# A fused graph-network layer on one core: each engine's work in another order, output three units behind, four output buffers

## The diff under test

The loops of PE, ACT and DVE call the same pieces of work in another order, and some pieces are cut in two: the opening bias product of a unit (`open_products`) from the rest, the sums and adds of a unit into halves, the square root from the squares before it (`deviation`, `deviation_node`), and the variance of the output from its inverse. The output of a node block now runs over three steps: the residual and the squares one step behind, the inverse and the root two, and the scaling and the store three. The output's buffer `yg` and its small companions go from two to four (all `n % 2` on them become `n % YD`). Some arrays of the setup are laid into `hg` and `yg` instead of having space of their own. The node blocks and the gathers stay as they are.

```diff
--- before
+++ after
+YD = 4
...
-        self.first, self.last = min(0, x_at[0]), max(at) + 2
+        self.first, self.last = min(0, x_at[0]), max(at) + 3
...
-        yg = sb("yg", [P, 2, UT, H])
+        yg = sb("yg", [P, YD, UT, H])
...
+        def lent(t, i):
+            return t[0:U, i, :, :].rearrange("p u n -> p (u n)")
+        src_f, dst_f = lent(hg, 0), lent(hg, 1)
+        in_first = src_f
+        cnt_f, in_final = lent(yg, 0), lent(yg, 1)
...
             for i in STEPS:
                 if i + ahead in plan.x_of:
                     load(plan.x_of[i + ahead])
-                if i - 1 in plan.node_of:
-                    store(plan.node_of[i - 1])
+                if i - 3 in plan.node_of:
+                    store(plan.node_of[i - 3])
             for s in range(YR):
                 mine = [n for n in range(CNT) if n % YR == s]
                 sp.wait_ge(stored[s], 16 * sum(2 if NODES[n][3] and NODES[n][3] // P + 1 < UT else 1 for n in mine))
...
                     s = (UT * k + u) % (ROWS * UT)
                     nc.tensor.transpose(XD[:, u * P:(u + 1) * P], rows[:, s, 1, :], ident[:, :]).then_inc(turned_d, 1)
 
-            def products(k):
+            def open_products(k):
                 if k == 0:
                     pe.wait_ge(w_tabled, 1)
                     pe.wait_ge(centred, 1)
...
                 else:
                     pe.wait_ge(scaled, k)
                 nc.tensor.matmul(Y[:, :], ones3[:, :], bias3[:, 0, :, :].rearrange("p u n -> p (u n)"), start=True, stop=False)
+
+            def products(k):
                 pe.wait_ge(xs_ready, k + 1)
                 pe.wait_ge(xd_ready, k + 1)
                 for u in range(UT):
...
                                                 start=False, stop=u == UT - 1 and j == 1)
                 last.then_inc(y_ready, 1)
 
-            def sums(k):
-                pe.wait_ge(picked, k + 1)
-                pe.wait_ge(em_made, k + 1)
+            def sums(k, half):
+                if half == 0:
+                    pe.wait_ge(picked, k + 1)
+                    pe.wait_ge(em_made, k + 1)
                 if k == 0:
                     pe.wait_ge(cnt_tabled, 1)
                     pe.wait_ge(rel_made, 1)
+                    pe.wait_ge(redo_ready, 1)
                 else:
-                    pe.wait_ge(added, UT * k)
-                for u, t in enumerate(plan.order[k]):
-                    c = 0 if u % 2 == 0 else W[plan.order[k][u - 1]]
-                    last = nc.tensor.matmul(M[u // 2][:, c:c + W[t]], em[:, k % 2, u, :], pick[:, u, 0:W[t]], start=True, stop=True)
-                    if u % 2 == 1:
-                        last.then_inc(m_ready, 1)
+                    pe.wait_ge(added, UT * (k - 1) + 2 * half + 2)
+                a, b = plan.order[k][2 * half:2 * half + 2]
+                nc.tensor.matmul(M[half][:, 0:W[a]], em[:, k % 2, 2 * half, :], pick[:, 2 * half, 0:W[a]], start=True, stop=True)
+                nc.tensor.matmul(M[half][:, W[a]:W[a] + W[b]], em[:, k % 2, 2 * half + 1, :], pick[:, 2 * half + 1, 0:W[b]],
+                                 start=True, stop=True).then_inc(m_ready, 1)
 
             def node_sources(n):
                 pe.wait_ge(x_loaded[n % XR], 16 * (n // XR + 1))
...
                 last.then_inc(n_y, 1)
 
             for i in STEPS:
-                if 0 <= i < U:
-                    sources(i)
-                    targets(i)
                 if i in plan.x_of:
                     node_sources(plan.x_of[i])
-                if i == 0:
-                    pe.wait_ge(counted, 1)
-                    turn(M0, cnt_f, turned_cnt)
+                if 0 <= i < U:
+                    open_products(i)
+                    sources(i)
+                if i - 2 in plan.x_of:
+                    node_logits(plan.x_of[i - 2])
+                if 0 <= i < U:
+                    targets(i)
                 if i == 1:
                     pe.wait_ge(flags_made, 1)
                     pe.wait_ge(rel_made, 1)
                     nc.tensor.matmul(M1[0:1, 0:8], ones_c[:, :], bad[:, :], start=True, stop=True).then_inc(flags_summed, 1)
-                    pe.wait_ge(redo_ready, 1)
                 if 0 <= i - 1 < U:
-                    sums(i - 1)
+                    sums(i - 1, 0)
                 if 0 <= i < U:
                     products(i)
-                if i - 1 in plan.x_of:
-                    node_logits(plan.x_of[i - 1])
+                if i == 0:
+                    pe.wait_ge(counted, 1)
+                    turn(M0, cnt_f, turned_cnt)
+                if 0 <= i - 1 < U:
+                    sums(i - 1, 1)
                 if i in plan.node_of:
                     node_products(plan.node_of[i])
 
...
                 for u in range(UT):
                     nc.scalar.activation(junk[:, 0, u, :], Y[:, u * P:(u + 1) * P], ACT.Square,
                                          accum_out=sumsq[:, k % 2, u:u + 1]).then_inc(squared, 1)
+
+            def deviation(k):
                 act.wait_ge(squared, UT * k + UT)
                 nc.scalar.activation(std[:, k % 2, :], sumsq[:, k % 2, :], ACT.Sqrt, bias=eps_c[:, :], scale=1.0 / H).then_inc(std_ready, 1)
 
...
                 for c in range(UT):
                     nc.scalar.activation(junk[:, 1, c, :], YN[:, c * P:(c + 1) * P], ACT.Square,
                                          accum_out=ss_n[:, n % 2, c:c + 1]).then_inc(n_squared, 1)
+
+            def deviation_node(n):
                 act.wait_ge(n_squared, UT * n + UT)
                 nc.scalar.activation(std_n[:, n % 2, :], ss_n[:, n % 2, :], ACT.Sqrt, bias=eps_c[:, :], scale=1.0 / H).then_inc(n_std, 1)
 
...
             for i in STEPS:
-                here, before = plan.node_of.get(i), plan.node_of.get(i - 1)
+                here, back1, back2, back3 = (plan.node_of.get(i - d) for d in range(4))
                 if 0 <= i < U:
                     evacuate_sources(i)
-                if before is not None:
-                    rectify_node(before)
+                    evacuate_targets(i)
+                if back3 is not None:
+                    norm_out(back3)
+                if back1 is not None:
+                    rectify_node(back1)
                 if 0 <= i < U:
-                    evacuate_targets(i)
-                if i in plan.group_of:
-                    make_gates(plan.group_of[i])
+                    variances(i)
                 if i in plan.x_of:
                     evacuate_nodes(plan.x_of[i])
+                if 0 <= i < U:
+                    deviation(i)
                 if i == 0:
                     act.wait_ge(turned_cnt, 1)
                     nc.scalar.activation(as_tiles(cnt_t), in_tiles(M0), ACT.Copy).then_inc(cnt_tabled, 1)
-                if before is not None:
-                    variances_out(before)
-                if 0 <= i < U:
-                    variances(i)
-                if before is not None:
-                    root_out(before)
+                if back1 is not None:
+                    variances_out(back1)
                 if here is not None:
                     variances_node(here)
+                if i in plan.group_of:
+                    make_gates(plan.group_of[i])
                 if 0 <= i < U:
                     rectify(i)
-                if before is not None:
-                    norm_out(before)
+                if back2 is not None:
+                    root_out(back2)
+                if here is not None:
+                    deviation_node(here)
 
             def message(t):
                 act.wait_ge(g_turned, t + 1)
                     for t, v in zip(range(lo, hi), vals):
                         offs[t] = v
 
-            def adds(k):
-                for u, t in enumerate(plan.order[k]):
-                    c = 0 if u % 2 == 0 else W[plan.order[k][u - 1]]
-                    ring = ring_a if t >= HALF else ring_b
-                    if u % 2 == 0:
-                        dve.wait_ge(m_ready, 2 * k + u // 2 + 1)
-                    if u >= 2:
-                        dve.wait_ge(added, UT * k + u - 1)
-                    here = ring[:, bass.ds(offs[t], W[t])]
-                    nc.vector.tensor_tensor(here, M[u // 2][:, c:c + W[t]], here, ALU.add).then_inc(added, 1)
+            def adds(k, half):
+                dve.wait_ge(m_ready, 2 * k + half + 1)
+                if half:
+                    dve.wait_ge(added, UT * k + 2)
+                a, b = plan.order[k][2 * half:2 * half + 2]
+                here = ring_a[:, bass.ds(offs[a], W[a])]
+                nc.vector.tensor_tensor(here, M[half][:, 0:W[a]], here, ALU.add).then_inc(added, 1)
+                here = ring_b[:, bass.ds(offs[b], W[b])]
+                nc.vector.tensor_tensor(here, M[half][:, W[a]:W[a] + W[b]], here, ALU.add).then_inc(added, 1)
 
             def root(k):
                 dve.wait_ge(std_ready, k + 1)
...
                 g, j = n // GG, n % GG
                 dve.wait_ge(n_h, n + 1)
```

(101 more changed lines are left out.)

## What the kernel has to compute

```python
em = jnp.concatenate([x[src], x[dst]], axis=-1)
em = jax.nn.relu(layer_norm(em @ msg_w + msg_b, msg_g, msg_beta))
em = em * edge_weights[:, None]
msgs = jax.ops.segment_sum(em, dst, num_segments=num_nodes)
counts = jax.ops.segment_sum(jnp.ones((src.shape[0], 1), x.dtype), dst, num_segments=num_nodes)
valid = (counts > 0).astype(x.dtype)
messages = msgs / (counts + 1e-08) * valid
gate = jax.nn.sigmoid(x @ gate_w + gate_b)
combined = jnp.concatenate([x, messages], axis=-1)
h_new = jax.nn.relu(layer_norm(combined @ upd_w + upd_b, upd_g, upd_beta))
y = gate * h_new + (1.0 - gate) * x
out = _layernorm(x + y, axis=-1)
```

## The kernel as it stood

| | |
|---|---|
| time before, median of 3 (lowest to highest) | 1211.53 us (1202.46 to 1211.73) |
| the profiled execution | 1211.85 us, span 1210.0 us |
| busy: PE / PEld | 911.1 (75%) / 795.4 (66%) us |
| busy: DVE / ACT | 899.0 (74%) / 891.2 (74%) us |
| busy: POOL | 770.9 us (64%) |
| chain that ended last | PE 40%, ACT 32%, DVE 13%, issue 10% |
| granted PE clock, mean of the span | 0.937 of full speed |

### Profiler output for the unedited kernel

One profiled execution on the slowest core, in us unless ns is written; L12 is line 12 of the kernel. 1 busy time (PEld: TensorE's weight loads), 2 busy tenths in 40 slices (PEclk: granted clock), 3 DMA queues, 4 the chain that ended last, 5 costly groups with the idle time before them and its releaser, 6 DMA issues.

```text
span 1210.0 us, 22270 instructions
## 1 busy us (share of the span) xinstructions
PE 911.1 (75%) x6230; PEld 795.4 (66%) x6230; DVE 899.0 (74%) x3423; ACT 891.2 (74%) x3579; POOL 770.9 (64%) x798
## 2 busy tenths in 40 slices
PE   1678888878878878878787777877877777877653
PEld 1657777667757767767677666766776767767553
DVE  4746878867866767788788787886778878778743
ACT  1337888877875868888877788786888888878765
POOL 2777777767766757767767677675776776764000
PEclk9979999979987979999999899998999999999876
DMA  2512333423433323323333333332332433332001
GB/s 68 152 53 64 100 97 92 104 77 86 106 82 81 105 75 99 104 80 103 103 77 102 88 101 96 97 103 77 101 102 80 105 101 94 98 92 62 27 27 33
DMA packets 130659, 105.72 MB, mean 87 GB/s; under 512 B 16298, under 2 KB 117504, under 8 KB 130532
## 3 DMA queue, kind: packets, MB, share of 16 engines
q0 software_dynamic: 25088, 51.43, 17.2%
q1 hardware_dynamic: 103840, 52.30, 15.1%
q10 hardware_dynamic: 1604, 0.53, 0.2%
HBM read 78.59 MB, written 25.60 MB: 86 GB/s over the span
## 4 chain that ended last, share of the span: by engine, by line
PE 40%; ACT 32%; DVE 13%; issue 10%; DMA 2%; DVEq 2%; SPq 1%; ACTq 0%
PE psum L522 13%; ACT og L751 10%; PE psum L586 7%; PE psum L570 7%; ACT junk L725 6%; PE psum L557 5%; ACT hg L732 4%; PE psum L536 3%; ACT em L705 3%; DVE yg L1027 3%; ACT xT L691 3%; DVE em L970 2%; PE psum L567 2%; DVE pick L937 2%; DVEq L946 1%
## 5 line engine op out<-in xcount | busy, mean ns | idle before, releaser
L468 POOL DMA_INDIRECT rows<-in_x_dram,src_i x392 | 387.9, 990 | 217.2 <-PE psum L508 104.3
L468 POOL DMA_INDIRECT rows<-in_x_dram,dst_i x392 | 378.4, 965 | 119.8 <-issue 119.8
L522 PE MATMUL psum<-msg_c,xT 128*128 128x128 f32 x1568 | 211.5, 291 | 90.2 <-ACT xT L691 90.2
L536 PE MATMUL psum<-pick,em 128*128 128x292 f32 (+52 forms) x784 | 179.9, 376 | 130.4 <-issue 119.0
L522 PEld LDWEIGHTS psum<-msg_c,xT 128*128 128x128 f32 x1568 | 194.8, 202 | 117.8 <-issue 117.8
L536 PEld LDWEIGHTS psum<-pick,em 128*128 128x128 f32 x784 | 138.2, 206 | 176.5 <-issue 156.4
L739 ACT ACTIVATE junk<-yg,y_neg 128x128 f32<-128x128 f32 x392 | 152.5, 390 | 74.5 <-DVE y_neg L1032 74.5
L725 ACT ACTIVATE junk<-psum 128x128 f32<-128x128 f32 x392 | 102.5, 275 | 91.1 <-PE psum L586 90.7
L751 ACT ACTIVATE og<-yg,y_off,y_rstd 128x128 f32<-128x128 f32 x392 | 160.0, 478 | 0.2 <-DVE y_off L1044 0.2
L1027 DVE SCALAR_TENSOR_TENSOR yg<-hg,gate_n,xg 128x128 f32<-128x128 f32 x392 | 114.7, 349 | 38.9 <-ACT hg L732 38.5
L937 DVE TENSOR_SCALAR pick<-iota_w,rel,wq 128x380 f32<-128x380 f32 (+55 forms) x392 | 128.6, 392 | 0.3
(11 more groups left out here) (137 smaller groups left out, 1516.4 us busy)
## 6 DMA issues: line engine op xcount, KB each, us to landing
xg<-in_x_dram SPq DMA_DIRECT2D x98, 256.0 KB, 3.7
out_dram<-og SPq DMA_DIRECT2D x97, 256.0 KB, 2.3
rows<-in_x_dram,src_i POOLq DMA_INDIRECT x392
rows<-in_x_dram,dst_i POOLq DMA_INDIRECT x392
dst_raw<-in_dst_dram SPq DMA_DIRECT2D x1, 194.0 KB
src_raw<-in_src_dram SPq DMA_DIRECT2D x1, 194.0 KB
w_raw<-in_edge_weight_dram SPq DMA_DIRECT2D x1, 194.0 KB
prev_raw<-in_dst_dram SPq DMA_DIRECT2D x1, 194.0 KB
```

The source lines that it names most:

```text
L468: nc.gpsimd.indirect_dma_start(rows[:, s, j, :], None, x, bass.IndirectOffsetOnAxis(ap=idx[:, t:t + 1], axis=0)).then_inc(gathered[s], 16)
L522: last = nc.tensor.matmul(Y[:, u * P:(u + 1) * P], xT[:, k % 2, j, u * P:(u + 1) * P], msg_c[:, j, :], start=False, stop=u == UT - 1 and j ...
L536: last = nc.tensor.matmul(M[u // 2][:, c:c + W[t]], em[:, k % 2, u, :], pick[:, u, 0:W[t]], start=True, stop=True)
```

## On the chip

| | before | after |
|---|---|---|
| time, median of 4 runs each (lowest to highest) | 1206.99 us (1197.11 to 1211.73) | 1115.43 us (1112.86 to 1116.42) |
| the profiled execution, its span | 1211.85, 1210.0 us | 1112.86, 1111.0 us |
| busy share PE / DVE / ACT / POOL | 75 / 74 / 74 / 64% | 85 / 79 / 79 / 69% |
| granted PE clock, mean of the span | 0.937 | 0.91 |

What follows compares the result with a forecast made beforehand. GpSimd's gathers were taken as the bound: ending at 1031 us, plus 101 us tail, less 20, plus 22 of late releases, plus 1.5 from span to time, gives 1135 us; range 1105 to 1180.

Steps and rivals of the forecast that it cites:

- floor: GpSimd's 784 gathers, 766.3 us busy plus 0.305 us issue each: 1005 us, or 10.3 us for each of 98 units.
- a loop through TensorE, ScalarE and VectorE set the pace: In the kernel before, units took 11.3 us between 600 and 800 us; TensorE released gather buffers late 86 times, 104.3 us.
- the three engines fit under the gathers' 10.3 us a unit: Per unit ScalarE is busy 9.0 us, VectorE 8.9, TensorE 8.9; all fit under 10.3 us if the order lets them overlap.
- Gathers end at 1031 us: Starting at 25.3 us and held by nothing, the gathers end at about 1031 us, where before they ended at about 1109.
- The tail is 101 - 20 = 81 us: After the last gather: 101 us in the kernel before, less an estimated 20 us for two units at 10 us.
- a starved ring: Gather buffers in short supply leave fewer units queued at the ring's end; an estimated 20 us off the tail.
- 22 us of late releases remain: Of 104.3 us that gathers waited for TensorE to release buffers, 22 us stay, since TensorE's clock will still dip.
- The other side: TensorE's node product waits for the second half of adds, behind VectorE's residual: 11.9 us a unit, about 1270 us; slower 0.05.
- average of 11.3 us a unit: Between 600 and 800 us of the kernel before, 142 gathers are 17.75 units of 11.3 us each.
- an order in which no engine waits at once for what it has just asked of another: How the change was described across TensorE, ScalarE and VectorE: it lets their work overlap and removes no work; no separate size.

Runs made afterwards that it cites:

- depth alone: The kernel before with four output buffers, the output's variance, inverse and root two steps behind, scaling and store three, order otherwise unchanged: 1222.29 us, ratio 1.0102.

## Review

### Why the prediction was right

The prediction was 1135 us, and the time is 1115.43 us, within its range of 1105 to 1180 us. It took GpSimd's gathers as a floor that the loop through the other engines would reach, and added the tail and some late releases of gather buffers. What the runs say of each step:

- **Before, a loop through TensorE, ScalarE and VectorE set the pace, and the gathers could go faster.** Right. With half of the gathers taken out of the kernel before, the time stayed (1213.86 us beside 1218.53), and GpSimd only waited longer for buffers, 598.1 us in place of 104.3.
- **After, the three engines fit under the gathers' 10.3 us a unit.** Right. A unit takes 10.09 us on the mean, GpSimd's wait for buffers fell from 104.3 to 13.3 us, and the chain of the kernel after is gathers and the 0.30 us between them for long stretches (600 to 640 us is one). With half of the gathers taken out of the kernel after, the time fell to 1060.34 us, and the engines' own loop took 9.56 us a unit.
- **Gathers end at 1031 us.** The last one ended at about 1028 us (it starts at 1027.1 and takes 0.94).
- **The tail is 101 - 20 = 81 us, because a starved ring has fewer units left at its end.** It was 1111 - 1028 = 83 us. From the last turning of target rows to the end it is 79.8 us before and 80.0 us after: the drain of the node blocks itself did not change. Only the queue ahead of it did: from the last gather's end to the last turning it was 21 us before and 3 us after.
- **22 us of late releases remain.** This term was too large, and it is the step that made the forecast 22 us high (the profiled execution took 1112.86 us). Of the 13.3 us that remain, 27 x 0.305 = 8 us are the gap before any gather, which the sum of the gathers held already; so 5 us remain, 17 less than forecast. The reading of the kernel before had the same double count: its 104.3 us of waits hold 86 such gaps, 26 us, and the 78 us that are left are what lies between the floor of 1031 us and the 1109 us where the gathers ended. The gathers without them came to 1028 - 5 = 1023 us in place of 1031, since they were busy for 759.3 us in place of 766.3; the tail took back 2 us.
- **The other side: the node product behind the second half of the adds closes a longer loop, 11.9 us a unit.** It did not come about in the change as a whole, but its kind is real. With TensorE's new order alone, the late second half of the sums stood ahead of VectorE's one-hot matrices and norm, and the kernel took 1311.64 us, 12.16 us a unit.

**The main cause** is the new order of ScalarE's and VectorE's work, taken together: what the next unit needs (its squares, root and norm) no longer stands behind what only a node block's output needs (residual, squares, scaling). That takes the engines' loop from 11.14 us a unit to under the gathers' rate. With this order, the output three steps behind and TensorE's old order the kernel took 1130.79 us (0.9321 of before). Put back in part on one engine, the old order costs more than the whole gain: with the output's squares ahead of the unit's on ScalarE 1316.12 us, with the residual ahead of the adds and the one-hot matrices ahead of the norm on VectorE 1264.76 us. TensorE's order adds some 15 us of gain, and only beside the others. The four buffers and the output three steps behind, with the order left as it was, gave 1222.29 us, which is no gain. Not shown is whether the new order needs the four buffers, and what the move of the gates is worth by itself.

The prediction's average of 11.3 us a unit hid how the old loop lost its time. The median unit took 10.4 us, about the gathers' own 10.3, and one in seven, in which ScalarE makes the gates, about 14 us. Since hardly any unit was faster than the gathers, such a loss was not made up. In the kernel after with half of the gathers the median unit takes 8.9 us and one with gates still 11.4 to 12.2 us. So the loss is mostly still there, but the ordinary units now run ahead of the gathers and make it up. That the slack pays for the slow units was no step of the prediction.

The prediction called the change "an order in which no engine waits at once for what it has just asked of another". Taken by the word it does not hold (ScalarE's squares still wait 75.6 us for the products in the kernel after), and it gave no way to tell a good order from a bad one: moving the scaling of the output out of the loop it stood in changed nothing (ratio 0.9981), and moving the copies ahead as well made it somewhat slower (1.0153, interval 1.0073 to 1.0233), because the residual, which needed the rectifying that now came later, held up ScalarE's squares.

The Trainium skill, page "PSUM — Partial Sum Buffer", section "Engine vs sequencer instructions", says that the queues of ScalarE, VectorE and GpSimd are strictly first in, first out. The runs agree: one pair of ScalarE's pieces turned round, with the same instructions, took the kernel from 1115.43 to 1316.12 us, and in the trace a unit's squares, ready when its products end, start 2.03 us later in the median, behind the output's squares, where it was 0.04 us.

The Trainium skill, page "Perfetto Trace Analysis", section "Identifying the Most-Contended Engine", takes the engine with the highest occupancy for the one to work on first. Here the measurement differs: after the change GpSimd has the lowest share, 69% beside 79% for VectorE and ScalarE and 73% for TensorE's weight loads (by which the section judges TensorE), and it sets the pace, since the 0.30 us between two gathers count as idle (230.4 us in all).

### What to carry to other kernels

- Follow one round of the chain in the kernel's steady part and mark each piece by who needs it: where a piece that only the output needs stands between two that the next unit needs, every unit pays for it, however low each engine's busy share is. Moving one such piece can leave the next one to close the loop, as the scaling moved alone did (0.9981).
- Look at the spread of the rounds and not only at their mean: the slow rounds (one in seven here) are made up only where the ordinary round is shorter than the floor.
- Treat the orders of the engines in a loop as one: one engine's part, put in or put back alone, can be worse than the old order, as three of these runs were (1.05 to 1.09 of before).
- Take a floor from the engine whose work cannot be reordered, with its gaps counted (0.94 + 0.30 us a gather here), and test it by halving that work: a time that stays says that the loop binds, one that falls says that the floor does.

### What was not expected of the hardware

The granted clock of TensorE fell while the kernel became faster: 0.937 of full speed on the mean before, 0.91 after, with TensorE busy 75% and 85% of the span (between 200 and 1000 us it was 0.94 and 0.93). Its busy time for the same 6230 matmuls rose from 911.1 to 949.1 us. After the change TensorE waited 33 times for rows that the gathers had not brought yet, 33.1 us in all. One such wait in the windows view of the kernel after (stretch in us, length, busy us of PE, PEld, DVE, ACT and POOL, granted PE clock, DMA share, GB/s):

```profile
600.00:602.40 2.40, 0.42 (x3) 0.17 (x3) 2.37 (x11) 1.23 (x7) 1.79 (x3) 1.00 0.16 44
602.40:604.80 2.40, 2.29 (x17) 2.05 (x18) 1.41 (x4) 1.33 (x3) 1.86 (x2) 0.97 0.19 55
604.80:608.40 3.60, 3.59 (x17) 3.60 (x18) 2.14 (x11) 1.92 (x5) 2.83 (x3) 0.54 0.51 124
608.40:612.00 3.60, 3.60 (x26) 2.84 (x25) 2.37 (x9) 3.57 (x21) 2.78 (x3) 1.00 0.48 135
```

TensorE was busy for 0.42 of 2.40 us while it waited for the rows, and then for 2.29 of 2.40 us at a granted clock of 0.97; the unit's products, which came next, took 3.58 us at 0.54, near the lower of its two levels (1.2 of 2.4 GHz), and then the clock was back at 1.00. At the higher level, in the kernel before, the same 16 products took 2.02 us. Such slow products, of over 3 us, are 8 of 98 units before and 24 after.

The three slowest kernels show a lower mean clock still: 0.848 with TensorE's new order alone, 0.866 with VectorE's two moves undone, 0.836 with the output's squares first, where TensorE was busy for 1056.2 us; their slow products are 45, 22 and 36 of 98. So part of what their loops cost comes as slower matmuls. A long loop alone does not bring it: with depth alone a unit took 11.20 us and the clock was 0.935. How much of the 200 us of the run with the output's squares first is the clock's was not separated by a run.
